# Reordering ScalarE's and VectorE's work in the first ten units of a dense mixture of experts

**Trace summary.** How to read it: one execution, slowest core, us unless ns; L and a number is a source line. 1 busy time by engine, 2 the same in 40 slices (tenths; PEclk the granted TensorE clock), 3 DMA queues, 4 the chain that set the end, 5 groups by cost and what they waited for, 6 DMA issues and landing times.

```text
span 369.7 us, 6102 instructions; the slowest of 8 cores (369.0 to 369.7 us)
## 1 busy us (share of the span) xinstructions
PE 348.5 (94%) x2064; PEld 274.7 (74%) x2064; DVE 263.7 (71%) x623; ACT 224.8 (61%) x464; POOL 186.5 (50%) x223
## 2 busy tenths in 40 slices
PE   7999887999999999999999889998999999999994
PEld 3444465877787778878788779987868686999993
DVE  5888789989969556477675686655877776745655
ACT  3689877577769665697754280113497868535321
POOL 0203555558777678767785306401446665734401
PEclk9999998999999999999999999999999999999999
DMA  6683426200000000000000099300030000000002
GB/s 163 168 240 86 97 74 166 74 1 0 2 2 0 2 0 3 0 1 2 0 0 2 21 283 288 93 0 3 2 114 1 2 0 2 4 0 2 2 0 59
DMA packets 18574, 18.07 MB, mean 49 GB/s; under 512 B 2480, under 2 KB 14864, under 8 KB 18416
## 3 DMA queue, kind: packets, MB, share of 16 engines
q1 hardware_dynamic: 18288, 17.61, 17.1%
q10 hardware_dynamic: 256, 0.07, 0.1%
HBM read 17.16 MB, written 0.52 MB: 48 GB/s over the span
## 4 chain that ended last, share of the span: by engine, by line
PE 66%; DVE 11%; ACT 6%; issue 4%; POOL 3%; POOLq 0%; DVEq 0%; ACTq 0%
PE bank L132 8%; PE bank L134 8%; PE bank L133 8%; PE bank L2079 4%; PE bank L2095 4%; PE bank L1966 3%; PE bank L1070 3%; PE bank L1072 3%; PE bank L1071 3%; PE bank L1779 3%; PE bank L1887 2%; PE bank L1790 2%; PE bank L1889 1%; PE bank L1888 1%; POOL m_hT_low L1249 1%
## 5 line engine op out<-in xcount | busy, mean ns | idle before, releaser
L1249 POOL TENSOR_TENSOR m_hT_low<-m_hs,m_hT_high 128x512 fp32r<-128x512 f32 x63 | 85.4, 1361 | 42.8 <-ACT m_hT_high L1173 42.7
L1387 DVE TENSOR_TENSOR m_hs<-m_hs,bank 128x512 f32<-128x512 f32 x64 | 43.5, 682 | 34.9 <-ACT m_hs L1167 22.7
L1173 ACT CAST m_hT_high<-m_hs 128x512 fp32r<-128x512 f32 x64 | 39.6, 618 | 14.3 <-DVE m_hs L1387 14.3
L1167 ACT ACTIVATE m_hs<-bank 128x512 f32<-128x512 f32 x64 | 38.3, 599 | 11.8 <-PE bank L134 11.5
L2242 ACT ACTIVATE second_work<-bank,kept_bg 128x256 f32<-128x256 f32 x32 | 13.4, 471 | 25.5 <-PE bank L134 25.5
L2518 DVE SCALAR_TENSOR_TENSOR second_work<-bank,kept_bu,second_work 128x256 f32<-128x256 f32 x32 | 14.0, 479 | 17.0 <-ACT second_work L2242 16.8
L1070 PE MATMUL bank<-m_hT_high,down_high 128*128 128x512 f32 x60 | 24.1, 402 | 0.1
L1071 PE MATMUL bank<-m_hT_low,down_high 128*128 128x512 f32 x60 | 23.8, 397 | 0.0
L1072 PE MATMUL bank<-m_hT_high,down_low 128*128 128x512 f32 x60 | 23.8, 396 | 0.0
L1196 ACT COPY spread<-bank 128x512 f32<-128x512 f32 x16 | 9.4, 588 | 14.4 <-PE bank L1024 14.2
L2079 PE MATMUL bank<-wd,second_work 128*128 128x128 f32 x128 | 17.1, 276 | 0.6 <-DVE second_work L2518 0.6
(11 more groups left out here) (565 smaller groups left out, 1086.0 us busy)
## 6 DMA issues: line engine op xcount, KB each, us to landing
stage<-in_w_gate_dram SPq DMA_DIRECT2D x8, 256.0 KB, 4.5
stage<-in_w_up_dram SPq DMA_DIRECT2D x8, 256.0 KB, 4.6
stage<-in_w_down_dram SPq DMA_DIRECT2D x8, 256.0 KB, 7.3
wg<-in_Wg_dram SPq DMA_DIRECT2D x1, 2048.0 KB, 12.0
wu<-in_Wu_dram SPq DMA_DIRECT2D x1, 2048.0 KB, 19.8
second_work<-in_bd_dram SPq DMA_DIRECT2D x1, 1024.0 KB, 6.0
const<-in_const_dram SPq DMA_DIRECT2D x1, 704.0 KB, 6.9
se<-in_slots_dram SPq DMA_DIRECT2D x1, 512.0 KB, 10.1
```

Of the source, the lines that this page charges most:

```text
L1167: nc.scalar.activation(hs[m % DEPTH][:, :], gate_bank[m % 2][:, :], ACT.Silu).then_inc(s["silu"], 1)
L1173: nc.scalar.copy(hT[m % DEPTH][0][:, :], hu[m % DEPTH]).then_inc(s["hh"], 1)
L1249: nc.gpsimd.tensor_tensor(hT[m % DEPTH][1][:, :], hu[m % DEPTH], hT[m % DEPTH][0][:, :].bitcast(F32), ALU.subtract).then_inc(s["h"], 1)
L1387: v.tensor_tensor(hu[m % DEPTH], hs[m % DEPTH][:, :], up_bank[m % 2][:, :], ALU.mult).then_inc(s["hu"], 1)
```

**Timings so far.**

| what | us |
|---|---|
| median of 3 runs | 372.06 (372.05 to 372.23) |
| the profiled execution | 371.99 |
| its span, slowest core | 369.7 (369.0 to 369.7) |
| TensorE busy | 348.5 (94%) |
| VectorE busy | 263.7 (71%) |
| ScalarE busy | 224.8 (61%) |
| GpSimd busy | 186.5 (50%) |

**Reference program.**

```python
# L0_attn (its second group of tokens ends inside the stage that is changed)
alpha = jnp.exp(-8.0 * softplus(forget_base) * sigmoid(forget))
xt = jnp.sqrt(1.0 - alpha ** 2 + 1e-06) * sigmoid(inp) * u
h = scan(h = alpha * h + xt)                       # along the tokens
out = einsum('nth,ch->ntc', gelu(gate) * h, Wo)    # added to x

# L0_ffn: dense mixture, 8 experts, F = 512
router_probs = softmax(einsum('bsh,he->bse', x, w_router))
gate_weights = softmax(einsum('bsh,he->bse', x, w_gating) / GATE_TEMP)
g = einsum('bsh,ehf->ebsf', x, w_gate)
u = einsum('bsh,ehf->ebsf', x, w_up)
expert_out = einsum('ebsf,efh->ebsh', silu(g) * u, w_down)
cw = router_probs * gate_weights
cw = cw / (jnp.sum(cw, axis=-1, keepdims=True) + 1e-09)
out = einsum('ebsh,bse->bsh', expert_out, cw)

# L1_ffn: its slot embeddings are normalised early, inside the dense mixture
se = layernorm(slot_embeds, slot_g, slot_b) * scale
```

**Patch.** The last part of the block before the mixture: the second group's first decay (a tanh and an exponential) goes ahead of the normalisation on ScalarE. On TensorE, the first group's logits move out of `routing` to a place between `up(1)` and `gate(2)`, and into bank 0; the recurrence's output in unit 7 waits for the third tanh in place of the centring. On ScalarE, the decays 2 and 3 leave unit 0 for units 1 and 2, and roundings of weights move back by a few units. On VectorE, the router's split comes first and both squares come after the copy of the turned tokens; input gating and scans of the recurrence are laid out anew over units 1 to 6, with the second scan cut in two; the weights of the first group begin in unit 5 in place of 4. The slots' statistics go from units 17 and 19 to units 18 and 22.

```diff
@@ class Recurrence
-    def scan(self, dve, nc, c):
+    def scan(self, dve, nc, c, sequences=(0, 1)):
         dve.wait_ge(self.s["xt"], c + 1)
-        for q in range(2 * c, 2 * c + 2):
-            at = slice(q * SEQ, (q + 1) * SEQ)
+        for q in sequences:
+            at = slice((2 * c + q) * SEQ, (2 * c + q + 1) * SEQ)
             last = nc.vector.tensor_tensor_scan(self.h[:, at], self.al[:, at], self.be[:, at], 0.0, ALU.mult, ALU.add)
-        last.then_inc(self.s["scan"], 1)
+        if 1 in sequences:
+            last.then_inc(self.s["scan"], 1)
@@ rg_lru, ScalarE, end of the block
                 load_set(6, ACT.Exp)
+                G.decay(act, nc, 0, 0)
                 next_norm.shift(act, nc, X, XN, 0, 2).then_inc(s["xn_next"], 1)
-                G.decay(act, nc, 0, 0)
@@ dense_mixture
-        LOGITS, CENTRE, EXPS, WEIGHTS, ROWS = ((1, 22), (2, 23), (3, 24), (4, 25), (9, 30))
+        LOGITS, CENTRE, EXPS, WEIGHTS, ROWS = ((1, 22), (2, 23), (3, 24), (5, 25), (9, 30))
-        SLOTS_MEAN, SLOTS_ROOT, SLOTS_NORM = (17, 19), (17, 19), (19, 26)
+        SLOTS_MEAN, SLOTS_ROOT, SLOTS_NORM = (18, 22), (18, 22), (19, 26)
-        SPLIT = {LATE_EXPERTS[k] * 3 + n: m + n for k, m in enumerate((4, 7, 12, 20)) for n in range(3)}
+        SPLIT = {LATE_EXPERTS[k] * 3 + n: m for k, at in enumerate(((5, 6, 7), (8, 9, 12), (13, 14, 16), (20, 21, 22))) for n, m in enumerate(at)}
-        logits_bank = banks[1], banks[0]
+        logits_bank = banks[0], banks[0]
@@ TensorE
                     if m == OUT:
-                        pe.wait_ge(s["ctr"], 1)
+                        pe.wait_ge(B.s["tanh"], 3)
-                        if m == LOGITS[i]:
-                            pe.wait_ge(B.s["tanh"], 3)
+                        if i and m == LOGITS[i]:
                             logits(i)
                     up(m)
+                    if m == LOGITS[0]:
+                        logits(0)
                     if m + 1 < ALL:
                         gate(m + 1)
@@ ScalarE
                     silu(m)
-                    if m == 0:
-                        B.decay(act, nc, 2, 2)
-                        B.decay(act, nc, 3, 3)
-                    if m == 1:
-                        staging.high(act, nc.scalar.copy, 3, [2])
+                    if m in (1, 2):
+                        B.decay(act, nc, m + 1, m + 1)
                     if m:
                         high(m - 1)
+                    if m == 4:
+                        staging.high(act, nc.scalar.copy, 3, [2])
@@ GpSimd
-                    if m == 2:
+                    if m == 5:
                         staging.low(pool, nc.gpsimd, 3, [2])
@@ VectorE
-                B.square(dve, nc, 0)
-                copy_turned(0)
-                B.square(dve, nc, 1)
-                v.memset(cwp[:, :], 0.0)
                 v.tensor_copy(wr2[0][:, :], wr[:, :]).then_inc(s["padz"], 1)
                 dve.wait_ge(s["padz"], 1)
                 v.tensor_tensor(wr2[1][:, :], wr[:, :], wr2[0][:, :].bitcast(F32), ALU.subtract).then_inc(s["padz"], 1)
+                copy_turned(0)
+                for c in range(2):
+                    B.square(dve, nc, c)
+                v.memset(cwp[:, :], 0.0)
@@ VectorE, first_stage(m)
-                        if m == 2 * c:
+                        if m == 2 * c + 1:
                             B.gate_input(dve, nc, c)
                             B.weigh_input(dve, nc, c)
-                        if m == 2 * c + 1:
-                            B.scan(dve, nc, c)
-                        if m == 2 * c + 3:
-                            B.gate(dve, nc, c)
+                    if m == 2:
+                        B.scan(dve, nc, 0)
+                    if m == 4:
+                        B.scan(dve, nc, 1, [0])
+                        B.gate(dve, nc, 0)
+                    if m == 5:
+                        B.scan(dve, nc, 1, [1])
+                    if m == 6:
+                        B.gate(dve, nc, 1)
@@ VectorE, routing and the loop of units
-                        if m == CENTRE[i]:
+                        if i and m == CENTRE[i]:
                             centre(i)
                     hidden(m)
+                    if m == CENTRE[0]:
+                        centre(0)
                     first_stage(m)
```

**Estimate beforehand.** The prediction took TensorE to set the pace in units 0 to 19, with VectorE limiting the gain. It summed 0.6 us (start), 1.2 (logits) and 1.2 (rest) to 3.0 us, giving 369.0 us, range 367.0 to 371.2.

**After the run.** The edit cost 1.1% of the run time.

The changed kernel is slower: over the comparable executions its time is 1.0112 times that of the kernel before (95% interval 1.0067 to 1.0157), 375.85 us in its best execution against 371.82 us. The plain medians are 389.11 us (375.85 to 389.85) and 372.14 us (371.82 to 375.0).

A forecast was written before the change was run, and what follows sets the result against it.

The forecast's parts named there:

- TensorE's wait of 0.86 us near 95 us: At 95.37 us, slots' statistics stand ahead of VectorE's product; this idle time was counted within 4.3 us of winnable waits.
- TensorE sets the pace: Units 0 to 19 of the dense mixture: TensorE bounds the time, and its idle time there can be won.
- 1.2 us from filling its first gap with the logits: Wait for the first silu: the logits' small matmuls, formerly behind this gap, now fill it, gaining 1.2 us.
- 0.6 us from an earlier start: Block's end before the mixture: decay moved into ScalarE's idle wait for the root lets transposes start about 0.6 us sooner.
- ceiling of 6.5 us: TensorE, units 0 to 19: about 6.5 us winnable at most, including 4.3 us of waits.
- 1.5 us for TensorE's half clock at 58 us: From 56 to 62 us, after the 0.73 us gap: granted clock 0.72, seven slow matmuls, some 1.5 us more.
- VectorE is full, so smaller gaps appear in units 5 to 12: VectorE, busy 47.68 of 50 us, limits the gain: long gaps in units 5 and 6 go, smaller ones appear.
- The way to a slower kernel that the forecast named: Units 5 to 12: 4 us of VectorE stretching beside GpSimd, or a clock drop too, ends at 373.5 us; slower 0.07.

**Why the prediction was wrong.**

The forecast was 369.0 us, a gain of 3.0 us; the kernel became 1.1% slower, some 4 us. The main cause is one line of the change, the place of the slots' statistics: moved from units 17 and 19 to 18 and 22, the first half's statistics no longer reach ScalarE's normalisation, which stayed in unit 19, in time. In the changed kernel ScalarE stood 3.79 us waiting for them with the next unit's silu behind it, and TensorE waited 1.97 us for that silu. With this line alone undone, the cores' spans fell from 371.9 to 373.9 us to 370.4 to 370.6 us; with this line alone put into the kernel before they rose from 369.0 to 369.7 us to 370.7 to 371.0 us. Moving the normalisation alone by one unit, in the changed kernel, gave back 1.2 of the 1.7 us that units 17 to 25 had lost, without touching VectorE.

1. TensorE's wait of 0.86 us near 95 us, for a product of VectorE behind the slots' statistics, was counted among what can be won: the reading of the row was right, the conclusion wrong. The forecast looked at who waited (VectorE's product) and not at who reads the moved result. ScalarE's normalisation kept its place in unit 19, and the statistics pass over VectorE and GpSimd first: from their start at 94.24 us to the scaled mean at 98.68 us 4.4 us went by, twice a unit of TensorE (2.1 us). In the kernel before, ScalarE had waited 0.15 us there, so there was no slack to spend. This step failed, and cost 1.7 us in place of a gain.
2. "TensorE sets the pace", and so 1.2 us from filling its first gap with the logits and 0.6 us from an earlier start: the mechanisms are there (the first gap fell from 1.34 to 0.75 us, the tokens came 0.4 us sooner), the gain is not. The kernel before with the opening part of the change alone (the first decay, the logits, the router's split and the squares) took 1.0015 times the time of before (1.0000 to 1.0029). What it won by the tokens went in the recurrence's two squares on VectorE, which now ran beside GpSimd's split of the weights and took 2.38 us in place of 1.37 us, and the logits' 1.2 us were only TensorE's, while VectorE had the next word. The forecast had named VectorE as the limit and yet counted these two terms in full; this was the inconsistent step of the sum. The forecast's ceiling of 6.5 us also held 1.5 us for TensorE's half clock at 58 us. Before, only two of the eight cores had it, and their units 0 to 17 took 43.5 us against 42.6 to 43.1 us on the others, so it was worth 0.4 to 0.5 us; half clock between 48 and 56 us, on four other cores, cost nothing.
3. "VectorE is full, so smaller gaps appear in units 5 to 12": right as a picture of the limit. With the second group's two products of the recurrence cut to 8 of 512 columns (four operations, the slots' statistics being back in their old place), which spared VectorE 2.1 us, units 0 to 17 fell by 1.75 us. But a full engine does not only limit a gain. Its items reach those that wait for them in the order of the program, and the weights, begun one unit later, were done at 72.38 us instead of 69.3 us, with TensorE waiting 1.40 us ahead of transposing them. With the weights begun in unit 4 again, that wait went, one for VectorE's product of unit 5 grew from 0.90 to 1.54 us, and units 0 to 17 took 43.1 to 43.3 us instead of 44.10 us, against 42.98 us before. This term, 0.8 to 1.0 us, was missing from the sum.
4. The way to a slower kernel that the forecast named was a stretching of VectorE's operations beside GpSimd's by 4 us in units 5 to 12, with a clock drop. Neither is the main cause. The stretching is real, but 1 us and in the squares. A clock drop did come, but behind the slots' wait: the three of six cores that had it lost 1.2 us more.

Put together for core 0 of the changed kernel: 0.6 us until unit 0 (0.25 us in the medians), 1.1 us in units 0 to 17, of which 0.8 to 1.0 us is the weights' place, and 1.7 us in units 17 to 25, the slots. With both undone, the new order was back at 369.3 to 369.6 us on three cores, that is at the time of before, and at 371.2 us on a fourth with a stretch of half clock: no gain from the rest of the reordering is to be seen, and so few cores cannot tell a small loss from none. Why the slots' line costs 1.3 us in the old order and 1.7 us in the new one stays open, and so do the 0.5 us that stayed when the normalisation alone was moved.

**What to carry to other kernels.**

When work is moved later in a schedule, look up every reader of its result on the other engines, add the latency of the whole chain (here 4.4 us over two engines), and compare it with the distance in units at which the reader stands; an in-order engine that waits for it holds up all that follows. Where two engines are both full, a gap filled on one is no gain by itself: cost the same item on the engine that sets the next release. And fewer columns do not make an operation short while another engine's operation holds it up: one of 96x8 elements took 1.07 us beside GpSimd's and 0.16 us alone.

**What the runs showed of the hardware.**

Short operations of VectorE with both inputs in SBUF ended when the GpSimd operation beside them ended. With the recurrence's products cut to 8 columns, one of 96x8 elements took 1.07 us, from 49.63 to 50.70 us, while a GpSimd operation ran from 49.18 to 50.68 us; two others ended at 59.06 and 62.94 us, where GpSimd's ended at 59.04 and 62.91 us; one with GpSimd idle took 0.16 us. VectorE's product of the unit, which reads one input from a PSUM bank, took 0.65 to 0.69 us in every unit of every core read here. The Trainium skill, in "SBUF — State Buffer", section "SBUF: two separate sides", states that VectorE and GpSimd share a pair of ports under an exclusive lock, which a VectorE operation with two SBUF inputs needs against a GpSimd operation that reads SBUF, and the loser waits for the whole instruction. The trace agrees: 1.07 against 0.16 us for the same shape.

The same TensorE wait had two prices. On core 0 of the changed kernel 1.97 us of idle time were followed by full clock; on core 2 1.96 us were followed by a granted clock of 0.58 (mean of the window) from 102 to 106 us. The windows of core 2 (us, busy times, granted clock), and some of its matmuls:

```profile
98.00:102.00 4.00, 2.01 (x10) 1.16 (x8) 0.97 (x3) 3.00 (x7) 1.17 (x3) 0.99 0.00 0
102.00:106.00 4.00, 4.00 (x12) 3.15 (x11) 3.70 (x6) 3.37 (x8) 3.77 (x4) 0.58 0.01 2
106.00:110.00 4.00, 4.00 (x26) 3.30 (x25) 3.90 (x14) 0.93 (x2) 3.35 (x3) 1.00 0.00 0
```

```profile
101.18 0.50 PE L132 MATMUL bank<-m_xT_high,gate_high 128*128 128x512 f32 x1 [1.96 <-ACT m_hs L1169]
...
102.42 0.63 PE L1071 MATMUL bank<-m_hT_low,down_high 128*128 128x512 f32 x1
102.85 0.63 PE L1072 MATMUL bank<-m_hT_high,down_low 128*128 128x512 f32 x1
...
105.63 0.39 PE L1070 MATMUL bank<-m_hT_high,down_high 128*128 128x512 f32 x1
105.86 0.40 PE L1071 MATMUL bank<-m_hT_low,down_high 128*128 128x512 f32 x1
```

Starts of matmuls are 0.43 us apart at the lower level, 1.2 GHz, and 0.23 us at the upper, 2.4 GHz. Cores 1, 2 and 7 fell there and took 23.2 to 23.3 us for units 17 to 25; cores 0, 3 and 6 did not and took 22.1 us. With the slots' statistics back in their old place, and so without the wait, none of four cores fell there. Since the slowest core is the metric, I count this 1.2 us to the price of the wait; that the wait causes the fall is not shown. With the normalisation moved instead, two cores had the same wait of 0.55 us at the turned tokens, and one of them fell to half clock 2.6 us later.

What half clock cost depended on the place. The fall of 3.4 us at 102 us cost 1.2 us, one of the same length at 58 us in the kernel before 0.4 to 0.5 us, and one between 48.7 and 52.1 us in the changed kernel, where VectorE was full, nothing: 44.07 us for units 0 to 17, against 44.08 us on a core whose clock stayed full.
